# Block mask on dealt channels, and score masks added by VectorE, in an attention and block-sparse FFN kernel

**Profile.** How to read it: one execution, slowest core, us unless ns; L and a number is a source line. 1 busy time by engine, 2 the same in 40 slices (tenths; PEclk the granted TensorE clock), 3 DMA queues, 4 the chain that set the end, 5 groups by cost and what they waited for, 6 DMA issues and landing times.

```text
span 127.6 us, 2091 instructions
## 1 busy us (share of the span) xinstructions
PE 119.0 (93%) x640; PEld 94.1 (74%) x644; DVE 84.0 (66%) x301; ACT 74.4 (58%) x163; POOL 75.6 (59%) x120
## 2 busy tenths in 40 slices
PE   6989883999999999999999999999999999999970
PEld 2456663988779888888988777777998667765860
DVE  0489985568898897998877722762257567853540
ACT  2237667352984249786919729869811496165430
POOL 6789888730799689978856976996920310000000
PEclk9999999589999999999999999999999999999999
DMA  2993000000000000000000000000000002000025
GB/s 60 254 275 115 0 3 3 5 0 0 0 3 0 0 5 0 0 0 3 0 5 0 0 0 0 0 0 5 0 0 0 3 5 80 5 0 0 0 82 164
DMA packets 6657, 3.42 MB, mean 27 GB/s; under 512 B 1140, under 2 KB 6389, under 8 KB 6646
## 3 DMA queue, kind: packets, MB, share of 16 engines
q1 hardware_dynamic: 6214, 3.09, 8.6%
q10 hardware_dynamic: 432, 0.20, 0.5%
HBM read 2.24 MB, written 1.05 MB: 26 GB/s over the span
## 4 chain that ended last, share of the span: by engine, by line
PE 80%; POOL 12%; DMA 3%; issue 2%; DVE 0%; DVEq 0%; ACT 0%; POOLq 0%
PE bank L727 21%; PE bank L731 19%; PE bank L728 19%; PE bank L773 6%; POOL rstd L339 3%; PE bank L829 3%; DMA cols<-in_L_c_dram 3%; PE bank L859 2%; PE bank L751 2%; POOL z_lo L348 2%; PE bank L886 2%; PE bank L839 1%; PE bank L838 1%; PE bank L845 1%; POOL z_hi L347 1%
## 5 line engine op out<-in xcount | busy, mean ns | idle before, releaser
L418 POOL TENSOR_TENSOR p_lo<-p_full,p_hi 128x512 fp32r<-128x512 f32 (+3 forms) x40 | 44.0, 1123 | 14.5 <-ACT p_full L502 14.5
L495 ACT ACTIVATE p_hi<-bank 128x512 fp32r<-128x512 f32 (+3 forms) x40 | 21.8, 546 | 12.0 <-PE bank L807 6.4
L502 ACT ACTIVATE p_full<-bank 128x512 f32<-128x512 f32 (+3 forms) x40 | 21.8, 544 | 1.0 <-POOL p_lo L418 1.0
L665 DVE SCALAR_TENSOR_TENSOR hid_lo<-bank,hid_hi 128x512 fp32r<-128x512 f32 x16 | 11.0, 690 | 13.6 <-ACT hid_hi L522 13.6
L773 PE MATMUL bank<-zt_hi,g_hi 128*128 128x512 f32 (+3 forms) x40 | 16.0, 419 | 0.1
L727 PE MATMUL bank<-p_hi,z_hi 128*128 128x512 f32 (+3 forms) x40 | 15.8, 394 | 0.0
L727 PE MATMUL bank<-g_hi,zt_hi 128*128 128x512 f32 (+3 forms) x40 | 15.7, 392 | 0.0
L728 PE MATMUL bank<-g_hi,zt_lo 128*128 128x512 f32 (+3 forms) x40 | 14.8, 371 | 0.0
L731 PE MATMUL bank<-g_lo,zt_hi 128*128 128x512 f32 (+3 forms) x40 | 14.8, 370 | 0.0
L728 PE MATMUL bank<-p_hi,z_lo 128*128 128x512 f32 (+3 forms) x40 | 14.5, 364 | 0.0
L731 PE MATMUL bank<-p_lo,z_hi 128*128 128x512 f32 (+3 forms) x40 | 14.5, 363 | 0.0
(11 more groups left out here) (169 smaller groups left out, 266.5 us busy)
## 6 DMA issues: line engine op xcount, KB each, us to landing
x<-in_L_attn_y_all_dram SPq DMA_DIRECT2D x4, 256.0 KB, 3.8
out_dram<-res SPq DMA_DIRECT2D x3, 256.0 KB, 2.3
w<-in_L_ffn_w_dram SPq DMA_DIRECT2D x2, 256.0 KB, 3.7
wmod<-in_L_wmod_dram SPq DMA_DIRECT2D x1, 256.0 KB, 4.6
out_dram<-res SPq DMA_DIRECT2D x2, 128.0 KB, 2.3
wmod<-in_L_wmod_dram ACTq DMA_DIRECT2D x1, 128.0 KB, 3.7
wk<-in_L_attn_Wk_dram SPq DMA_DIRECT2D x1, 64.0 KB, 3.3
wq<-in_L_attn_Wq_dram ACTq DMA_DIRECT2D x1, 64.0 KB, 3.4
```

Of the source, the lines that this page charges most:

```text
L418: pool.tensor_tensor(p_lo[:, s, w:], p_full[:, n % 2, w:], p_hi[:, s, w:].bitcast(F32), ALU.subtract).then_inc(p_lo_pool, 1)
L495: nc.scalar.activation(p_hi[:, s, w:], src, ACT.Exp).then_inc(p_hi_s, 1)
L502: nc.scalar.activation(p_full[:, n % 2, w:], src, ACT.Exp).then_inc(p_full_s, 1)
L665: nc.vector.scalar_tensor_tensor(out=hid_lo[:, m, :], in0=turned_bank(f"h{n}")[:], scalar=0.0, in1=hid_hi[:, m, :].bitcast(F32), op0=ALU.m ...
```

**Starting point.**

- time, median of 3 runs: 127.98 us (127.89 to 129.39)
- profiled execution, its own time: 129.32 us
- its span in the profile: 127.6 us
- busy, TensorE matmul: 119.0 us, 93%
- busy, VectorE / ScalarE / GpSimd: 84.0 / 74.4 / 75.6 us
- chain that ended last, shares: TensorE 80%, GpSimd 12%, DMA 3%
- TensorE, 30 to 120 us: busy in all of it, at full granted clock
- TensorE, 20.0 to 30.0 us: busy 8.04 us, granted clock 0.83
- TensorE, 22.3 to 25.5 us: busy 3.20 us, granted clock 0.59

**Computes.**

```python
mod = (silu(c) @ wmod).reshape(6, 1, 128)            # sa, ca, ga, sb, cb, gb
ga = sign(ga) * maximum(abs(ga), 0.25)               # gb in the same way
h = layernorm(x) * (1 + ca) + sa
q, k, v = (h @ Wq + bq) / sqrt(128), h @ Wk + bk, h @ Wv + bv
weights = softmax(where(causal, q @ k.T, -inf))      # 2048 x 2048
x = x + ga * (weights @ v @ Wo + bo)
h = layernorm(x) * (1 + cb) + sb
prob = softmax(h @ w_router + b_router)              # 2048 x 16
mask = one where a block is among the 4 best of its token
hid = relu(h @ w1.T + b1)                            # 2048 x 512
y = (hid * mask of the channel's block) @ w2.T + b2
out = x + gb * y
```

**Modification.** The four lists are written anew. Beside that, by parts:

- The hidden channels are dealt: w1 is loaded so that tile m holds the channels 4p + m, and b1 and w2 are read in the same order. Each partition p of any hidden tile then belongs to block p // 8, so one mask of 128 partitions (`keep`) serves all four tiles. The choice is repeated 8 times along the channels by VectorE (`chosen`), turned by TensorE to 128 partitions and copied by ScalarE.
- The fourth matmul of the hidden tiles goes. VectorE reads the hidden bank, applies relu and multiplies by the mask into SBUF (`hid_full`); ScalarE copies that to the high part; GpSimd forms the low part for tiles 0 to 11 and VectorE for tiles 12 to 15.
- The causal matmul of the 12 diagonal score tiles of groups 1 to 3 goes. VectorE adds the triangle (`unseen`) to 128 columns of the PSUM bank, and ScalarE waits for that. Group 0 keeps its matmuls there. In the row maxima, group 0 gets a causal matmul per row (4 of them) and a plain reduction; the other groups reduce each chunk by itself and join the chunks with a short reduction.
- GpSimd's chain for the gates has five instructions up to `ga_wide` in place of eleven, and VectorE makes `lift2`. The router's sums take fewer, and partly other, VectorE instructions.

```diff
-z0 i0 i1 i2 i3 i4 z1 i5 i6 i7 i8 i9 i10 i11 i12 z2 i13 i14 i15 n0 i16 i17 i18 i19 i20 i21 i22 i23 i24 i25 q0
-i26 i27 n1 a0 a1 z3 a2 a3 q1 n2 b0 a4 z4 a5 s0 a6 s1 a7 z5 a8 n3 a9 s2 a10 s3 q2 a11 w0 w1 a12 w2 b1 w3 a13 z6
-a14 s4 a15 s5 a16 s6 a17 s7 a18 z7 a19 a20 s8 w4 a21 w5 a22 w6 a23 s9 s10 o0 w7 q3 s11 w8 b2 w9 z8 a24 w10 a25
-s12 a26 s13 w11 s14 a27 a28 s15 a29 s16 a30 w12 s17 o1 w13 s18 w14 a31 z9 s19 a32 w15 a33 w16 a34 n4 s20 a35
...
-a36 w17 s21 a37 s22 a38 w18 a39 r0 w19 b3 s23 w20 w21 s24 s25 w22 w23 s26 s27 s28 o2 w24 m0 w25 s29 s30 n5 s31
-h0 w26 w27 h1 s32 r1 h2 s33 w28 w29 s34 w30 s35 s36 m1 w31 h3 w32 n6 s37 s38 w33 s39 w34 w35 w36 r2 w37 w38
-w39 d0 d1 o3 d2 d3 m2 h4 h5 y0 d4 h6 h7 d5 n7 h8 h9 r3 h10 d6 d7 h11 d8 m3 d9 d10 h12 h13 d11 h14 h15 d12 y1
-d13 d14 d15 d16 d17 d18 d19 y2 y3 y4
+z0 i0 i1 i2 i3 i4 z1 i5 i6 i7 i8 i9 i10 i11 i12 z2 i13 i14 i15 i16 i17 i18 n0 z3 i19 q0 i20 i21 i22 n1 a0 a1
+i23 a2 q1 a3 n2 a4 b0 z4 a5 a6 s0 a7 a8 z5 s1 s2 a9 s3 a10 q2 a11 w0 n3 a12 b1 w1 a13 w2 w3 a14 s4 s5 a15 s6
+a16 z6 a17 s7 s8 a18 s9 a19 z7 a20 z8 w4 s10 a21 a22 w5 q3 a23 s11 w6 a24 w7 b2 w8 a25 w9 w10 a26 s12 a27 s13
+w11 o0 s14 s15 w12 o1 z9 s16 w13 s17 a28 w14 a29 s18 a30 w15 a31 n4 s19 a32 a33 w16 s20 a34 s21 a35 w17 a36
+w18 a37 s22 a38 r0 a39 s23 w19 w20 b3 h0 w21 w22 s24 w23 s25 s26 s27 m0 w24 s28 n5 o2 w25 s29 s30 w26 s31 s32
+w27 r1 s33 s34 w28 w29 w30 s35 m1 s36 s37 w31 h1 s38 h2 w32 n6 h3 w33 s39 w34 r2 w35 w36 w37 w38 w39 h4 d0 m2
+o3 d1 d2 d3 h5 h6 d4 y0 h7 h8 d5 n7 h9 d6 h10 r3 d7 h11 d8 h12 y1 m3 d9 h13 d10 h14 d11 h15 y2 d12 d13 d14 d15
+d16 d17 d18 d19 y3 y4
 """
 SCALAR_PLAN = """
-z0 z1 z3 n0 a1 q0 n1 a2 q1 n2 a3 z4 e0 z5 e1 e2 n3 q2 e3 z6 e4 e5 c0 e6 e7 e8 z7 e9 e10 e11 q3 e12 e13 c1 e14
-e15 z8 e16 a4 e17 e18 n4 e19 e20 a5 e21 e22 e23 e24 e25 c2 e26 e27 m0 e28 n5 h0 e29 e30 e31 h1 e32 e33 e34 a6
-m1 h2 e35 e36 n6 e37 e38 e39 h3 c3 y0 h4 m2 h5 a7 h6 h7 n7 h8 h9 y1 h10 h11 m3 h12 h13 y2 h14 h15 y3 y4
+z0 z1 z3 n0 a1 q0 n1 a2 q1 n2 z4 a3 e0 z5 e1 q2 e2 e3 n3 e4 e5 e6 z6 c0 e7 z7 e8 e9 q3 e10 z8 e11 e12 e13 c1
+e14 e15 a4 e16 e17 n4 e18 a5 e19 e20 e21 e22 e23 e24 c2 e25 m0 e26 e27 n5 e28 e29 e30 e31 e32 e33 e34 e35 h0
+m1 a6 h1 e36 n6 e37 e38 h2 h3 e39 c3 h4 m2 y0 h5 h6 a7 h7 n7 h8 h9 y1 h10 h11 m3 h12 h13 y2 h14 h15 y3 y4
 """
 VECTOR_PLAN = """
-g0 z1 g1 a0 z3 g2 n0 g3 q0 s0 s1 n1 s2 s3 z10 q1 b0 s4 n2 s5 s6 s7 s8 z5 s9 s10 n3 s11 s12 b1 s13 q2 s14 s15
-s16 s17 s18 z6 s19 s20 s21 s22 s23 z7 x0 g4 b2 s24 s25 s26 s27 s28 s29 s30 q3 z8 x1 g5 s31 z9 s32 s33 s34 n4
-s35 s36 s37 s38 s39 b3 m0 c0 x2 g6 n5 h0 m1 h1 c1 h2 n6 h3 m2 c2 x3 g7 h4 h5 f0 h6 h7 n7 h8 h9 m3 c3 h10 h11
-h12 h13 h14 h15 f1 f2 f3 f4
+g0 z1 g1 a0 g2 z3 n0 z10 g3 q0 s0 n1 s1 s2 s3 q1 s4 b0 s5 s6 n2 s7 s8 z5 s9 s10 s11 s12 b1 s13 n3 s14 q2 s15
+z11 s16 s17 s18 i8 s19 z6 s20 z7 i9 s21 s22 i10 s23 s24 b2 s25 i11 s26 s27 q3 z8 x0 g4 x1 g5 s28 z9 s29 s30
+s31 n4 s32 s33 s34 s35 s36 i20 s37 i21 s38 s39 i22 i23 b3 m0 c0 h0 x2 n5 g6 m1 c1 i36 i37 h1 i38 n6 h2 i39 h3
+m2 c2 h4 x3 g7 h5 h6 f0 h7 h8 n7 h9 h10 m3 c3 h11 f1 h12 h13 k12 k13 h14 h15 k14 k15 f2 f3 f4
 """
 GPSIMD_PLAN = """
-z0 z2 z5 z1 p0 p1 u0 p2 u1 p3 z6 l0 l1 l2 l3 l4 l5 l6 l7 l8 z3 l9 l10 l11 u2 p4 l12 l13 z4 l14 l15 l16 l17 l18
-p5 l19 l20 l21 l22 l23 l24 l25 l26 l27 l28 p6 l29 l30 l31 l32 l33 u3 l34 l35 l36 l37 l38 l39 p7
+z2 z0 z5 z7 p0 z8 z1 p1 u0 p2 u1 p3 z6 l0 l1 l2 l3 l4 l5 l6 u2 l7 l8 l9 l10 l11 l12 l13 z4 l14 p4 l15 p5 l16
+l17 l18 l19 l20 l21 l22 l23 u3 l24 l25 l26 l27 l28 l29 l30 l31 l32 l33 p6 l34 l35 k0 l36 k1 l37 l38 l39 k2 k3
+k4 p7 k5 k6 k7 k8 k9 k10 k11
 """
 
...
@@ -71,6 +76,7 @@
     NH = HID // P
     PADS = 8 - TOPK
     KEYS = NBLK + PADS
+    PER = P // NBLK
     QSCALE = float(D) ** -0.5
     assert D == P and wq_in.shape[1] == P and HID == GW and NG == 4
...
@@ -169,8 +176,9 @@
         C, B2, BQ, BK, BV = range(5)
         silu = sb("silu", [P, 4])
         mod = sb("mod", [P, 6])
-        SA, CA, GA, SB_, CB, GB = range(6)
-        gate = sb("gate", [P, 6])
+        SA, CA, GA, GB, SB_, CB = range(6)
+        MOD_TILE = (0, 1, 2, 5, 3, 4)
+        gate, half_sign = sb("gate", [P, 6]), sb("half_sign", [P, 2])
...
@@ -241,6 +248,9 @@
         def tile(a, n):
             return a[:, n * P:(n + 1) * P]
 
+        def dealt(a):
+            return a.rearrange("p (q m) -> p m q", m=NH)
+
         def tokens(a, g):
...
@@ -257,8 +267,23 @@
         def one_turn(g):
             return g >= 2
 
+        def masked_by_tensor(g):
+            return g < 1
+
+        def vector_halves(n):
+            return n in VECTOR_HALVES
+
         def hid_lo_done(n):
-            return turn_out, turn_of[f"h{n}"] + 1
+            by_vector = vector_halves(n)
+            return hid_lo_dve if by_vector else hid_lo_pool, sum(vector_halves(k) == by_vector for k in range(n + 1))
+
+
+        def hides(t):
+            g, j = tile_of[t]
+            return g >= HIDES_FROM and j >= GT * g
+
+        def hidden_to(t):
+            return sum(hides(k) for k in range(t + 1))
 
...
@@ -303,7 +328,7 @@
             load(bo_row[:], row(bo_in), bias_vo_in_s)
             load_x(3)
             load_column(B2, b2_in, b2_in_s)
-            load(w1[:], w1_in.rearrange("(m p) d -> p m d", p=P), w1_in_s)
+            load(w1[:], w1_in.rearrange("(p m) d -> p m d", p=P), w1_in_s)
             load(b1_row[:], row(b1_in), w1_in_s)
             load(w2[:], w2_in, w2_in_s)
...
@@ -348,23 +373,13 @@
                 pool.tensor_tensor(tokens(z_lo, g), norm_rows(g), tokens(z_hi, g).bitcast(F32),
                                    ALU.subtract).then_inc(z_tok_s, 1)
 
-            def lift_and_gates():
-                pool.tensor_copy(lift2[:, 0:1], mod[:, SB_:SB_ + 1])
-                ahead(pool.tensor_scalar(gate[:, CB:CB + 1], mod[:, CB:CB + 1], 1.0, None, ALU.add))
-                for s, sign in ((GA, SA), (GB, SB_)):
-                    last = pool.tensor_scalar(gate[:, sign:sign + 1], mod[:, s:s + 1], 0.0, 2.0, ALU.is_ge, ALU.mult)
-                step(last)
-                pool.tensor_scalar(lift2[:, 1:], base[:, 1:], gate[:, CB:CB + 1], None, ALU.mult).then_inc(lift_s, 1)
-                for s, sign in ((GA, SA), (GB, SB_)):
-                    last = pool.tensor_scalar(gate[:, sign:sign + 1], gate[:, sign:sign + 1], -1.0, None, ALU.add)
-                step(last)
-                for s, sign in ((GA, SA), (GB, SB_)):
-                    last = pool.tensor_scalar(gate[:, s:s + 1], mod[:, s:s + 1], gate[:, sign:sign + 1], 0.25,
-                                              ALU.mult, ALU.max)
-                step(last)
-                for s, sign in ((GA, SA), (GB, SB_)):
-                    last = pool.tensor_scalar(gate[:, s:s + 1], gate[:, s:s + 1], gate[:, sign:sign + 1], None, ALU.mult)
-                step(last)
+            def gates():
+                both = slice(GA, GB + 1)
+
+                step(pool.tensor_scalar(half_sign[:], mod[:, both], 0.0, 0.5, ALU.is_ge, ALU.subtract))
+                step(pool.tensor_tensor(gate[:, both], mod[:, both], half_sign[:], ALU.mult))
+                step(pool.tensor_scalar(gate[:, both], gate[:, both], 4.0, 0.5, ALU.mult, ALU.max))
+                step(pool.tensor_tensor(gate[:, both], gate[:, both], half_sign[:], ALU.mult))
                 pool.tensor_scalar(ga_wide[:], ident[:], 0.0, gate[:, GA:GA + 1], ALU.mult, ALU.add).then_inc(gate_s, 1)
                 pool.wait_ge(b2_in_s, 16)
                 pool.tensor_scalar(gbb2[:], gate[:, GB:GB + 1], cols[:, B2:B2 + 1], None, ALU.mult).then_inc(gate_s, 1)
@@ -388,12 +403,8 @@
...
                     pool.tensor_tensor(silu[:, 3:4], cols[:, C:C + 1], silu[:, 2:3], ALU.mult).then_inc(silu_s, 1)
                 elif i == 6:
                     pool.wait_ge(mod_out, 1)
-                    pool.wait_ge(base_made, 1)
-                    lift_and_gates()
+                    gates()
                 elif i == 1:
-                    step(pool.memset(future[:], 0.0))
-                    pool.affine_select(out=future[:, GW - P:], in_=future[:, GW - P:], compare_op=ALU.is_ge, fill=FAR, base=0,
-                                       pattern=[[-1, P]], channel_multiplier=1).then_inc(future_made, 1)
                     step(pool.memset(causal[:].bitcast(F32), 0.0))
                     pool.affine_select(out=causal[:], in_=causal[:].bitcast(F32), compare_op=ALU.is_ge, fill=FAR, base=0,
                                        pattern=[[-1, P]], channel_multiplier=1).then_inc(causal_made, 1)
@@ -402,15 +413,16 @@
                     pool.memset(back[0:1, P:P + 1], 1.0)
                     pool.memset(xn2[:, :, :, 0:1], 1.0)
                     pool.memset(nmax[:], 0.0).then_inc(ones_made, 1)
-                elif i == 3:
-                    step(pool.memset(pick[:], 1.0))
-                    step(pool.affine_select(out=pick[:], in_=pick[:], compare_op=ALU.is_ge, fill=0.0, base=0,
-                                            pattern=[[1, HID]], channel_multiplier=-BLK))
```

(147 more changed lines are left out.)

34 lines of the change are left out of this document (18 added, 16 removed).

**Predicted.** GpSimd's chain was taken to bound the kernel until about 22 us, and TensorE from there to the end. The terms: 128.0 - 4.5 - 1.2 - 0.5 + 1.0 + 0.3 = 123.1 us, range 121.0 to 125.6 us.

**Effect.** Change in run time: -2.9%.

The kernel after takes 124.9 us, the median of 4 runs (124.86 to 124.94), against 127.98 us before: 3.1 us or 2.4% less. The executions of the kernel before fall into two groups, of 21 beside the experiments 14 at 127.66 to 128.05 us and 7 at 129.06 to 129.40 us, and the four beside the kernel after fell two and two (median 128.65 us; the ratio to them is 0.971, 95% interval 0.963 to 0.979). Beside the experiments the kernel before had medians of 127.94, 127.95 and 127.78 us; a difference of 0.2 us between kernels measured at different times is not told from chance.

What follows compares the result with a forecast made beforehand.

Steps and rivals of the forecast that it cites:

- matmuls off TensorE: Hidden and score tiles on TensorE's path: mask and causal matmuls removed, some added for group 0's row maxima; 4.5 us net gain.
- the start: Until about 22 us, where GpSimd's chain bounds: 1.2 us gained by shorter gate steps and 0.5 us by recovered clock.
- longer ways: Added time: 1.0 us for hidden tiles at the end, 0.3 us for masking between score matmul and exponential.
- the gates: GpSimd's chain at the start, for which TensorE stands still 1.96 us: shortened by moved and halved steps, 1.2 us gained.
- the clock behind the idle stretch: Clock of 0.59 of full speed right after TensorE's standstill at the start: may recover, 0.5 us counted.
- block mask: Hidden tiles on TensorE: 0.23 us removed from each of 16, 3.7 us gained.
- triangles: Score tiles on TensorE: 0.11 us or less removed from each of 12, about 1.2 us gained.
- new ones: Row maxima of group 0: four causal matmuls come back to TensorE, about 0.4 us lost.
- The longer way of a hidden tile: Before its down projection: VectorE, ScalarE, then GpSimd; VectorE does two passes for the last four tiles, 1.0 us lost.
- GpSimd keeps pace narrowly: Feed-forward part: GpSimd's 1.28 us per hidden tile fits within TensorE's some 1.4 us for a hidden and a down tile.
- VectorE's masking of triangles: Between score matmul and exponential: lengthens the turn of three score banks, 0.3 us lost.

**Why the direction was right and the gain was smaller.**

The forecast was 123.1 us, from 128.0 by: 4.5 us of matmuls off TensorE, 1.7 us at the start, less 1.3 us for longer ways. Measured were 124.9 us against 127.98 us. The direction held, and the measured time lies in the range; the sum was near for the start, wrong in how much of TensorE's work would count and in the price of the longer ways, and it lacked the last store. That the time lies in the range of 121.0 to 125.6 us is luck in part: with the turning and store of group 2's result left at the end, a move that the forecast did not count, the kernel took 125.92 us.

**The main cause of the 3.1 us is the shorter gate chain, not the masks.** That chain, five GpSimd instructions in place of twelve, put into the kernel before by itself, gave 1.5 us (126.43 against 127.94 us). The earlier turning and store of group 2's result is worth 0.6 to 1.0 us (1.0 us when undone in the kernel after, 0.64 us when done in the kernel before with the new gate chain). All the rest, masks moved off TensorE included, is what remains: 0.5 us (the kernel after with that turning last, 125.92 us, its executions from 125.34 to 126.22 us, against 126.43 us of the gate chain alone) to 0.9 us (the kernel after, 124.90 us, against 125.79 us with gate chain and earlier turning alone). That rest is a balance of the masks, the four rewritten lists, the row maxima and the router's sums together; no run moved the masks alone.

**The start: near in sum, by two errors against each other.** The forecast counted 1.2 us for the gates and 0.5 us for the clock behind the idle stretch, 1.7 us; 1.5 us were measured. All of it is the gates: with the short chain alone the matmul that had waited starts 1.47 us earlier. The clock gave nothing to the median. The stretch of 0.59 from 22.3 to 25.5 us was read in an execution of 129.32 us, whose mean clock is 0.987; of 14 executions of the same kernel at 127.66 to 128.05 us, 13 have a mean clock of 0.99 to 1.00, which leaves no room for it. What the low clock costs shows in 7 others of 21, which took 1.4 us more at a mean clock of 0.979 to 0.987; the executions of each kernel with the short chain lie within 0.9 us of each other.

**The matmuls taken out: right in size, wrong that all of it is gained.** The forecast took TensorE for the path from 22 us to the end also after the change, so that 3.7 us of block mask and 1.2 us of triangles, less 0.4 us of new ones, would count whole. The triangles did: with the twelve matmuls back the kernel took 125.9 us, 1.0 us more. The block mask did not: with a fourth matmul of the same size in every hidden tile, 3.7 us of work, the kernel took 126.76 us, 1.86 us more; in the feed-forward part only 1.0 of 2.8 us showed. TensorE stands still there for 1.85 of 27.6 us, where with the old masks it was busy throughout.

**The longer way of a hidden tile: sized too small.** With the mask on VectorE a hidden tile passes VectorE, ScalarE and then GpSimd or VectorE again for its low part. The forecast counted 1.0 us for it at the end and held that GpSimd keeps pace narrowly with 1.28 us a tile. The pass took 1.29 us, but VectorE waited 2.5 us, in five waits, for GpSimd to free a buffer. With low parts of 128 columns alone, GpSimd's pass at 0.46 us in place of 1.29 us and VectorE's at 0.29 us in place of 0.69 us, the kernel took 122.76 us: 2.1 us, twice what was counted, hang on these passes. The 0.3 us for VectorE's masking of triangles fits: 1.2 less 0.3 us were counted for the move, and 1.0 us was measured when it was undone.

**What was not seen: the block choice became a wait of TensorE.** TensorE waited four times, 2.6 us in all, where it had not waited before. The larger part of it in attention is the order of TensorE's list: in group 1 the turning comes 4.2 us behind the router's last product, where it came 5.8 us behind, while VectorE's way between them grew only from 4.8 to 5.1 us. With the turning one or two steps later the kernel took 123.96 us, 0.94 us less, all of it from attention, where 1.5 us of what masks and triangles saved had been lost to two of these waits. VectorE's way itself counts in the feed-forward part: with the router's sums as before the kernel took 124.07 us, 0.83 us less, nearly all of it there. In the feed-forward part the later turning gave nothing, since the hidden tiles need VectorE behind the same choice: TensorE waited 0.8 us for a bank that VectorE had yet to read. Attention shows the balance well: about 1.7 us of matmuls less (four masks 0.9 and twelve triangles 1.2, less 0.4 for the new ones), 1.5 us of new waits, and 0.3 us gained.

**What was not seen either: the tail.** From TensorE's last turning to the end pass 4.3 us before and 3.3 us after: before, three stores of 512 KB together are left for these last microseconds, after, two of 256 KB together. With the turning of group 2's result put back at the end they are 4.3 us again, and the time is 125.92 us.

Put together from the profiled executions: 1.5 us of gates, 0.3 us of attention, 0.4 us of feed-forward part and 1.0 us of tail are 3.2 us, against 3.1 us between the medians.

What stays open: how the 2.1 us of the low-part passes divide between their own length and the hold-up of VectorE's choice, since the kernel with the thin passes changes both at once, and how the 0.83 us of the router's sums divide between fewer instructions and a luckier moment.

**What to carry to other kernels.**

Work taken off the engine that bounds a kernel pays only where the engines that take it over stay off the path: price the new chain of one tile (here 0.69 + 0.62 + 1.29 us against 0.59 + 0.69 us) and ask in what order their queues serve it, not only whether they have idle time. When a list of steps is written anew, compare for each step how long its input takes with how long the list leaves for it (here 5.1 us against 4.2 us), and time each part of the change by itself: a moved store and a shorter chain of tiny instructions made most of the gain that the title of the change gives to the masks. Sending a large store ahead of the last work, and not together with the last small stores, was worth 0.6 to 1.0 us here.
